# Gated cross-attention and int8 feed-forward block: new orders on four queues, four input buffers in the second stage, weight rounding in thirds

**Profiler page.** One profiled execution on the slowest core, in us unless ns is written; L12 is line 12 of the kernel. 1 busy time (PEld: TensorE's weight loads), 2 busy tenths in 40 slices (PEclk: granted clock), 3 DMA queues, 4 the chain that ended last, 5 costly groups with the idle time before them and its releaser, 6 DMA issues.

```text
span 1446.6 us, 31428 instructions
## 1 busy us (share of the span) xinstructions
PE 1254.8 (87%) x9594; PEld 940.5 (65%) x9640; DVE 1089.4 (75%) x2203; ACT 1060.3 (73%) x1742; POOL 654.4 (45%) x724
## 2 busy tenths in 40 slices
PE   3879889898898988889998899897288887999998
PEld 3667777777777777777777777775234444666665
DVE  2777777777777777777777777776289998788887
ACT  4668877788777887778877778785266664887876
POOL 6234444444444444444445444343398771333333
PEclk9899999999999999999999999998599999999999
DMA  3233333333333333333333323332243330444544
GB/s 102 58 89 97 101 92 97 95 94 100 92 95 96 91 101 92 93 101 89 102 92 94 102 84 102 96 111 69 71 133 113 102 101 1 146 157 138 169 141 151
DMA packets 155145, 146.60 MB, mean 101 GB/s; under 512 B 41952, under 2 KB 142560, under 8 KB 155104
## 3 DMA queue, kind: packets, MB, share of 16 engines
q1 hardware_dynamic: 155104, 146.08, 34.1%
HBM read 78.39 MB, written 34.60 MB: 78 GB/s over the span
## 4 chain that ended last, share of the span: by engine, by line
issue 38%; PE 24%; POOL 17%; DVE 7%; DMA 7%; SPq 3%; ACT 2%; POOLq 1%; DVEq 0%; ACTq 0%
PE psum L907 10%; PE psum L936 7%; DMA r_rows<-r_dram 6%; DVE acc_max L1134 5%; POOL o_f L469 5%; POOL xres L439 5%; POOL xn L457 2%; POOL ln_rs L449 1%; SPq L342 1%; PE psum L843 1%; PE psum L828 1%; POOL o_lo L473 1%; PE psum L801 1%; PE psum L829 1%; SPq L282 1%
## 5 line engine op out<-in xcount | busy, mean ns | idle before, releaser
L595 ACT ACTIVATE probs<-psum 120x512 f32<-120x512 f32 x512 | 296.6, 593 | 141.4 <-PE psum L829 128.9
L1023 DVE TENSOR_REDUCE m_neg<-psum 128x4 f32<-128x480 f32 x512 | 328.7, 652 | 92.3 <-PE psum L801 86.6
L828 PE MATMUL psum<-q_pair,kh_hi 128*120 128x256 f32 x1024 | 282.4, 297 | 2.3 <-ACT probs L595 1.1
L907 PE MATMUL psum<-xqT,w1q 128*128 (+1 forms) x978 | 249.1, 383 | 26.5 <-DVE acc_max L1134 18.3
L829 PE MATMUL psum<-q_max,kh_lo 80*120 80x256 f32 x1024 | 268.8, 284 | 0.0
L801 PE MATMUL psum<-kh_hi,q_pair 128*128 128x480 f32 x512 | 210.8, 412 | 52.2 <-DVE m_neg L1023 51.6
L710 ACT ACTIVATE h_i<-psum,hid_bias,hid_scale 128x512 int16<-128x512 f32 x256 | 178.4, 779 | 55.2 <-PE psum L907 45.4
L828 PEld LDWEIGHTS psum<-q_pair,kh_hi 128*120 128x120 f32 x1024 | 188.8, 184 | 43.8 <-issue 37.7
L829 PEld LDWEIGHTS psum<-q_max,kh_lo 80*120 80x120 f32 x1024 | 188.2, 184 | 9.6
L469 POOL TENSOR_TENSOR o_f<-od,r_rows 128x512 f32<-128x512 f32 x64 | 82.4, 1287 | 237.9 <-DMA r_rows<-r_dram 161.1
L907 PEld LDWEIGHTS psum<-xqT,w1q 128*128 128x128 bf16 x1024 | 92.0, 98 | 130.6 <-DVE acc_max L1134 29.0
(11 more groups left out here) (149 smaller groups left out, 2755.6 us busy)
## 6 DMA issues: line engine op xcount, KB each, us to landing
x_t<-x_dram SPq DMA_DIRECT2D x64, 512.0 KB, 4.1
x_t<-in_x SPq DMA_DIRECT2D x64, 256.0 KB, 2.7
r_rows<-r_dram SPq DMA_DIRECT2D x128, 128.0 KB
x_dram<-xres SPq DMA_DIRECT2D x64, 256.0 KB, 2.3
out<-y_t SPq DMA_DIRECT2D x32, 512.0 KB, 3.2
kh_hi<-k_hi_n SPq DMA_DIRECT2D x256, 60.0 KB, 2.2
od<-od SPq DMA_DIRECT2D x64, 128.0 KB, 2.0
ctx_t<-in_ctx SPq DMA_DIRECT2D x32, 240.0 KB, 5.4
```

The source lines that it names most:

```text
L595: act.activation(probs[0:KEYS, c, hl:hl + 2], bank[B_ST[p % 2]][0:KEYS].rearrange("k (e s) -> k e s", e=2), ACT.Exp, scale=SCALE).then_inc ...
L828: pe.matmul(dst, kh_hi[:, r // 2, h, j, r % 2, c], q_pair[:, r, c, h], start=True, stop=False)
L907: last = pe.matmul(bank[banks + i], w1q[:, c, f * P:(f + 1) * P], xqT[:, c, bass.ds(g * GROUP, GROUP)], start=(c == 0), stop=(c == CH - 1))
L1023: dve.tensor_reduce(m_neg[:, par, t, h:h + 4], bank[B_S[u % 2]][:, 0:HH * KEYS].rearrange("p (h k) -> p h k", h=HH), AX.X, ALU.max, negate ...
```

**Starting point.**

| | us |
|---|---|
| median of 3 runs | 1448.03 (1446.02 to 1449.28) |
| the profiled execution, its own time | 1448.45 |
| its span, from first to last instruction | 1446.6 |
| busy in the span: TensorE, VectorE, ScalarE, GpSimd | 1254.8, 1089.4, 1060.3, 654.4 |

**Reference program.**

```python
x = x + tanh(g_xattn) * attention(layernorm(x), ctx, ctx, Wq, bq, Wk, bk, Wv, bv, Wo, bo)   # 16 heads of 16
x = x + tanh(g_ffn)   * ffn(layernorm(x), w1, b1, w2, b2)                                   # 256 -> 1024 -> 256

def quant_act_uint8(x):                      # one scale for the whole tensor
    s = max(max(x), EPS) / 255
    return clip(round(x / s), 0, 255) * s
def quant_weight_int8_perchannel(w):         # one scale for each row
    s = max(max(abs(w), axis=1), EPS) / 127
    return clip(round(w / s), -128, 127) * s
def ffn(x): return quant_linear(relu(quant_linear(x, w1, b1)), w2, b2)
```

**Patch.** SyncE: the load of x goes behind the low keys, the high keys ahead of the store, w2 is loaded after step 6. GpSimd: `residual_base` behind `first_normalised`, `o_low` ahead of `context_low`. ScalarE: `context_high` behind `exp_pair` 4 instead of 7. VectorE: `residual_statistics` behind unit 5 instead of 0; `integer_weights` in three pieces, w1 in steps 3, 4, 5 and w2 in steps 60, 61, 62. Step 65 (`last_step`): denominators, second value product and reciprocals of the last batch move ahead of older work. Stage two: four buffers, of which two become `y_t` in stage three; VectorE normalises groups 0 and 1 itself, and GpSimd only passes their semaphores on.

```diff
-        x2_t = sc("x2_t", [P, 2, GT, D])
+        x2_t = sc("x2_t", [P, 4, GT, D])
+        y_t = x2_t[:, 2:4]
...
+        def last_step(i):
+
+            return isinstance(i, int) and i == BATCH + 1
...
                     odd_heads_moved(other, halved(r, turn, -3))
-                if exists(i, -1) and exists(i, 3):
-                    sp.wait_ge(xres_ready, i)
-                    load_x(i + 3, slot(r, 3))
+                if last_step(i):
+                    denominators(i - 2, par)
                 if exists(i, -3):
                     reciprocals_spread(i - 3, other, halved(r, turn, -3))
...
                     keys_low_spread(i, halved(r, turn, 0), r // 2, par, par)
-                if exists(i, -2):
+                if exists(i, -1) and exists(i, 3):
+                    sp.wait_ge(xres_ready, i)
+                    load_x(i + 3, slot(r, 3))
+                if exists(i, -2) and not last_step(i):
                     denominators(i - 2, par)
+                if exists(i, 1) and r % 2 == 1:
+                    keys_high_spread(halved(r, turn, 1), ((r + 1) // 2) % 2)
                 if exists(i, -4):
                     store(i - 4, r)
-                if exists(i, 1) and r % 2 == 1:
-                    keys_high_spread(halved(r, turn, 1), ((r + 1) // 2) % 2)
...
-                if isinstance(i, int) and i == BATCH - RING:
+                if isinstance(i, int) and i == 6:
                     sp.wait_ge(w_int, 1)
...
-            load_b(0, 0)
-            load_b(1, 1)
-            with sp.Fori(0, GROUPS // 2 - 1) as j:
-                for r in range(2):
-                    g = j * 2 + r
+            for g in range(4):
+                load_b(g, g)
+            with sp.Fori(0, GROUPS // 4 - 1) as j:
+                for r in range(4):
+                    g = j * 4 + r
                     sp.wait_ge(centred, g + 1)
-                    load_b(g + 2, r)
+                    load_b(g + 4, r)
...
-                if exists(i, -1):
-                    residual_base(i - 1, slot(r, -1), turned(r, turn, -1))
                 if exists(i, 2):
                     rstd(i + 2, par)
                     first_normalised(i + 2, par, slot(r, 2))
+                if exists(i, -1):
+                    residual_base(i - 1, slot(r, -1), turned(r, turn, -1))
                 if exists(i, -3):
                     normalised_output(i - 3, other, halved(r, turn, -3))
+                    o_low(i - 3)
                 if r % 2 == 1 and exists(i, 3):
                     context_low(halved(r, turn, 3), ((r + 3) // 2) % 2)
-                if exists(i, -3):
-                    o_low(i - 3)
...
-            pool.wait_ge(var2_ready, 1)
-            pool.wait_ge(x2b_loaded[0], 16)
-            centre(0, mean2[:, 0:GT])
             pool.wait_ge(scale2_ready, 1)
             group_scalars(0, 0)
-            groups(pool, step_b)
+            for g in range(2):
+                pool.wait_ge(first_scaled, g + 1)
+                pool.sem_inc(lnv_ready, 1)
+                pool.sem_inc(centred, 1)
+            for g in range(4):
+                step_b(g, g, 0)
...
+                    if p == 4 and r % 2 == 1 and exists(i, 3):
+                        context_high(halved(r, turn, 3), ((r + 3) // 2) % 2)
                     if p == 5 and exists(i, -3):
                         o_high(i - 3)
...
-                if r % 2 == 1 and exists(i, 3):
-                    context_high(halved(r, turn, 3), ((r + 3) // 2) % 2)
...
+                if last_step(i):
+                    values(i - 2, slot(r, -2), 1)
                 if exists(i, -4):
                     output(i - 4, halved(r, turn, 1))
                 for p in range(PAIRS):
-                    if p == 2 and exists(i, -2):
+                    if p == 2 and exists(i, -2) and not last_step(i):
                         values(i - 2, slot(r, -2), 1)
...
+                if last_step(i):
+                    reciprocal_sums(i - 2, par, halved(r, turn, -2))
                 if exists(i, -4):
                     dve.wait_ge(xres_ready, i - 3)
...
-                if isinstance(i, int) and i == 3:
+                if isinstance(i, int) and 3 <= i < 6:
                     dve.wait_ge(w1_loaded, 16)
-                    integer_weights(w1_raw, s_w1, r_w1, w1_int, [P, FC, D])
-                if isinstance(i, int) and i == BATCH:
+                    integer_weights(i - 3, w1_raw, s_w1, r_w1, w1_int, [P, FC, D])
+                if isinstance(i, int) and BATCH - RING <= i < BATCH - 1:
                     dve.wait_ge(w2_loaded, 16)
-                    integer_weights(w2_raw, s_w2, r_w2, w2_int, [P, CH, FF])
+                    integer_weights(i - BATCH + RING, w2_raw, s_w2, r_w2, w2_int, [P, CH, FF])
                 for u in range(UNITS):
                     if exists(i, 0):
                         maxima(i, par, u)
-                    if u == 0 and exists(i, -4):
-                        residual_statistics(i - 4, r)
...
+                    if u == 5 and exists(i, -4):
+                        residual_statistics(i - 4, r)
...
+            for g in range(2):
+                dve.wait_ge(x2b_loaded[g], 16)
+                for t in range(GT):
+                    at = g * GT + t
+                    last = dve.tensor_scalar(u_t[:, g, t], x2_t[:, g, t], mean2[:, at:at + 1], scale2[:, at:at + 1],
+                                             ALU.subtract, ALU.mult)
+                last.then_inc(first_scaled, 1)
```

More of the change, by code:

```diff
@@ L173, in build @@
         h_q = sc("h_q", [P, 2, FC, GROUP], BF16)
-        y_t = sc("y_t", [P, 2, GT, D])
         psum = keep.enter_context(nc.psum_tensor("psum", [P, 8, 512], F32))
@@ L190, in build @@
             for n in ("kh_hi_landed", "kh_lo_landed", "den_landed", "o_moved", "r_saved", "r_landed"))
-        x2b_loaded = [sem(f"x2b_loaded{i}") for i in range(2)]
+        x2b_loaded = [sem(f"x2b_loaded{i}") for i in range(4)]
         x2c_loaded = [sem(f"x2c_loaded{i}") for i in range(2)]
@@ L196, in build @@
         whi, wlo, sel_ready, w_int, wT_done, wT_ready = (sem(n) for n in ("whi", "wlo", "sel_ready", "w_int", "wT_done", "wT_ready"))
-        dve_chain = sem("dve_chain")
+        dve_chain, first_scaled = sem("dve_chain"), sem("first_scaled")
         ln1_bn_t, ln1_mv_t, ln1_ve_s, ln1_rstd, xn_ready, mean_negated, shift_ready, xn_second = (
@@ L502, in group_scalars, with centre @@
                 pool.tensor_copy(ms_t[:, slot, 1], scale2[:, bass.ds(g * GT, GT)]).then_inc(ms_ready, 1)
-            def centre(r, mean):
-                pool.tensor_tensor(v_t[:, r], x2_t[:, r], mean.unsqueeze(2).to_broadcast([P, GT, D]),
+            def centre(slot, mean):
+                pool.tensor_tensor(v_t[:, slot % 2], x2_t[:, slot], mean.unsqueeze(2).to_broadcast([P, GT, D]),
                                    ALU.subtract).then_inc(centred, 1)
@@ L509, in step_b @@
                 r = slot % 2
[L510 to L513, removed]
+                if not later(g, 2):
+                    group_scalars(g + 1, slot + 1)
+                    return
+                pool.wait_ge(x2b_loaded[slot], 16 * turn + 16)
+                pool.wait_ge(ms_ready, g + 1)
+                centre(slot, ms_t[:, slot, 0])
                 if ahead(g, 1):
@@ L521, in step_b @@
                                    ALU.mult).then_inc(lnv_ready, 1)
-            pool.wait_ge(var2_ready, 1)
-            pool.wait_ge(x2b_loaded[0], 16)
-            centre(0, mean2[:, 0:GT])
             pool.wait_ge(scale2_ready, 1)
             group_scalars(0, 0)
-            groups(pool, step_b)
+            for g in range(2):
[4 more added lines that the diff above has]
+                step_b(g, g, 0)
+            with pool.Fori(1, GROUPS // 4 - 1) as j:
+                for i in range(4):
+                    step_b(j * 4 + i, i, j)
+            for g in range(GROUPS - 4, GROUPS):
+                step_b(g, g % 4, g // 4)
             pool.wait_ge(top_hid, 1)
@@ L1025, in maxima, with integer_weights @@
                                   AX.X, ALU.max, negate=True).then_inc(max_done_u, 1)
[L1027 to L1033, removed]
+            def integer_weights(piece, raw, scale, recip, ints, shape):
+                if piece == 0:
+                    link(dve.tensor_reduce(scale[:], raw, AX.X, ALU.max, apply_absolute_value=True))
+                    link(dve.tensor_scalar(scale[:], scale[:], Q_EPS, 1.0 / 127.0, ALU.max, ALU.mult))
+                    link(dve.reciprocal(recip[:], scale[:]))
+                elif piece == 1:
+                    link(dve.tensor_tensor(raw, raw, recip[:].unsqueeze(2).to_broadcast(shape), ALU.mult))
+                else:
+                    round_int(ints[:], raw).then_inc(w_int, 1)
             def reciprocal_sums(b, par, nth):
@@ L1126, in _ @@
             dve.tensor_scalar(scale2[:], scale2[:], small[:, 4:5], None, ALU.mult).then_inc(scale2_ready, 1)
+            dve.wait_ge(scale2_ready, 1)
             for r in range(RING):
```

(2 more changed lines are left out.)

**Effect.** The kernel now needs 5.9% less time.

The changed kernel takes 1361.39 us (median of 4 runs, 1359.92 to 1364.17); the kernel before, on the same chip, 1447.15. The ratio is 0.9408 (95% interval 0.9388 to 0.9428). The profiled execution has 1360.53, its span 1358.7, 87.9 less than before.

| stretch | before | after | difference | the sum had |
|---|---|---|---|---|
| up to step 2 | 60.17 | 57.09 | -3.1 | 0 |
| steps 2 to 5 | 61.78 | 58.74 | -3.0 | -2.6 |
| steps 6 to 59 | 816.36 | 736.65 | -79.7 | -70.8 |
| steps 60, 61 | 29.90 | 32.02 | +2.1 | |
| step 62 to the reduction | 65.48 | 64.35 | -1.1 | with 60, 61: +3.1 |

What follows compares the result with a forecast made beforehand. TensorE sets the pace (215.43 of 240 us busy), so its waits can be won. Terms -37.3 - 33.5 - 2.6 + 4.1 - 1.0 - 3.4 = -73.7 from 1448.45 give 1374.7; own range 1366 to 1385, 8 in 10 1360 to 1409.

Steps and rivals of the forecast that it cites:

- second rival: Steps 6 to 59: all of TensorE's idle time goes, 3.09 instead of 2.62 a pair, 1362.0 us; chance 0.10.
- Context and `o_low`: Even steps: earlier context copy and o_low remove TensorE's whole 1.38 us wait, 37.3 us over 27 pairs.
- Statistics: Steps 6 to 59: residual statistics behind unit 5 cut the wait for maxima by 0.62 a step, 33.5 us.
- the 15 that the text allowed: Sign in the changed trace: TensorE's wait for the maxima under 15 us in all.
- The order costs nothing: GpSimd's and SyncE's new order, steady step: high keys leave 8.8 into the step, 1.4 us spare, cost 0.
- last rival: SyncE's queue closes a ring: late residual_base delays high keys and the first score unit; 1472 us, chance 0.04.
- w1: Steps 3 to 5: w1's thirds shift VectorE work between steps, nothing won (-2 to +2); steps 4, 5 gain 2.6 otherwise.
- VectorE's piece was not longer: w1's pieces: beside GpSimd's product VectorE's did not grow, so nothing was added for shared SBUF ports.
- The rival of the ports: Steps 4 and 61: middle weight pieces each stand 1.3 for GpSimd, sum 2.6 higher, 1377.3 us; chance 0.06.
- w2: Steps 60 to 62: pieces moved from the drain, where they cost nothing, add 7.3 against 3.2 won, net +4.1 us.
- step 65: Drain: the last value product going ahead of twelve output products gains 1.0 us (bounds 0 and 2.86).
- Start of stage two: VectorE makes the first two groups while GpSimd stands 7.18 us; gain 3.4 us (bounds 0 and 3.8).

Runs made afterwards that it cites:

- context_alone: The kernel before with only the context's two new places: ScalarE's copy behind exponential 4, GpSimd's o_low ahead of context_low; 1399.84 us, ratio 0.9678.
- w2_in_drain: The changed kernel with the three pieces of w2 in one go in step 64 again; 1355.78 us, ratio 0.9378 to the kernel before.

**Why the prediction was right or wrong.**

It forecast 1374.7, a gain of 73.7; the profiled executions differ by 87.9. The direction and the two main terms held, one of them with its size off; several steps failed, and the 1361.4 lies below the forecast's own 1366 to 1385. It lies beside the second rival's 1362.0, but by luck: that rival had all its extra 12.7 from pairs of 27.1 (3.09 less), whereas a pair is 27.26. Steps 6 to 59 gave 8.9 more than summed; the rest of the 14.2 lies in other stretches of the table.

- **Context and `o_low`**: the mechanism as put, shown by context_alone. The size was off: "all of the 1.38 goes" should have been 1.64, 27 x 1.64 = 44.3 instead of 37.3. This term is half of the 14 by which the sum was short.
- **Statistics**: 0.65 a step against 0.62, 35.1 against 33.5. The wait that is left, 29.2 in all, passed the 15 that the text allowed: 16.1 lie in steps 6 to 59, where the maxima that unit 5 waits for still come some 0.3 late instead of 0.1, and the other 13.1 in the steps before 6 and in 60 to 62. The size is right, but the step did not see on what it rests: alone the move is worth 2.3.
- **"The order costs nothing"**: so it is, the keys leave 8.95 into the step where 8.8 was worked out, and no wait for them appears. But the text asked only what the new order costs, not what the old one would cost beside the other parts: 121 us. The last rival saw that late high keys can eat the whole gain, but it hung them on the new order's wait for `residual_base`. The runs show them late in the old order, behind a store that waits for the moved statistics; the change takes this ring out.
- **w1**: steps 2 to 5 gave 3.0 against 2.6. **"VectorE's piece was not longer"** holds for the product (2.29) but missed the rounding behind it, which was longer by 1 us, so rows 9 held the port already. The rival of the ports was right that the pieces of steps 4 and 61 meet GpSimd (0.99 on VectorE, 1.34 on GpSimd, beside its sum and not beside its normalisation), but it summed to +2.6: step 4 paid 1.0, step 61 nothing for GpSimd's stand, and each rounding got some 0.95 shorter, which no rival had.
- **w2**: "in the drain it cost nothing" held (w2_in_drain). Its pieces cost 2.75, 2.33 and about 1.2, together 6.3, not 7.3; **step 65**, put at 1.0, is not shown to have given anything, as its undoing adds 0.9 in a trace whose clock fell before it. Both together came to +1.0 instead of +3.1.
- **Up to step 2**: 3.1 that no term of the sum had. GpSimd stood 14.18 for the output bias with `residual_base` ahead of the normalised half, and the text costed the order in the steady step alone; but kernels that keep this order reach step 2 up to 2.6 sooner than the kernel before did, so the cause of the 3.1 stays open.
- **Start of stage two**: 1.6 instead of 3.4, and the step failed in two sentences. GpSimd's return to pass semaphores "at best 3.8 sooner" was wrong, since nothing but its first product stands: ScalarE began 2.3 behind the reduction, not 8.1. And "the rest of the stage moves as a whole" was wrong: the stop slid behind the two groups and VectorE stood 6.98 there.
- **Stage three "unchanged"**: 1.5 shorter, within what the same code took in the other kernels.

**What to carry to other kernels.**

Ask of a reordering not only what it costs but what else in the change would cost without it: here orders that are worth nothing alone hold one swap that decides over 121 us, because a DMA that waits for a moved instruction had others queued behind it. The bracketed waits of TensorE were lower bounds here (1.38 for 1.64, 0.46 for 0.65); start-to-start distances against the unstalled pattern give the price. Before a difference of 1 us is put down to an edit, look whether the clock fell in the same stretch. When a few buffers or groups are made early, follow the first late one through every engine's written order: what is early may queue behind what is late.

**What the runs showed of the hardware.**

- A wait of TensorE of 2.60 us cost 4.2: behind it the granted clock was 0.50 and 0.66 for 2 us each.
- GpSimd's stop behind its reduction, 7.2 to 8.5 us, belongs to its first two-operand instruction; copies and semaphore increments pass ahead of it. The Trainium skill (GPSIMD Engine Reference, Instruction dispatch) states about 6 us, with no instruction of its own, for the first call of freshly loaded code; that this is the stop here no run shows.
- VectorE's rounding of 128 x 2048 values takes 1.22 us alone, its product 2.29; beside GpSimd's two-operand instruction either grew by about 1 us, or GpSimd's by up to 1.34. Beside GpSimd's normalisation of 128 x 256 the product did not grow (step 61).
